# A four-layer graph and expert network on one core: experts in two parts of four graphs, and the second graph layer and the last layer as one stage

## What was changed

- The experts' two parts are of 32 node tiles each (23 and 23 tiles of 512 rows). For the second part, the zero blocks are issued one for each expert tile from tile 12 on, not all together four tiles before the part begins.
- Stages C and D are one stage. In each of its steps every engine does D's work on tile n - 13 and C's on tile n. The order of a step is D then C on PE, and C, D, then the combination and layernorm of a later graph on DVE.
- The aggregate is formed transposed, 512 nodes at a time: `xsC` is the stationary operand and `adjT` the moving one with 512 columns. The transposes of the aggregate fall away. The factor `s_out` now varies along the free axis; it goes through DRAM once and comes back as a broadcast over the partitions, and DVE multiplies the aggregate by it.
- The softplus runs for half a graph at a time, so twice as often with half the elements.
- The routed weights of a tile's expert, both layers (512 KB), come by one DMA for each tile into a ring of four, 64 in all; DVE adds the shared weights in place.

```diff
-TPS = (48, 16)
-T0S = (0, 48)
+TPS = (32, 32)
+T0S = (0, 32)
...
-        def route_end_sp(sp, q):
-            base, end = R0S[q], R0S[q] + E * CAPS[q]
+        def pad_tail(sp, q):
+            end = R0S[q] + E * CAPS[q]
             if q == 0:
-                sp.wait_ge(r_zero, 1)
+                sp.wait_ge(s_bias, 1)
             sp.dma_start(xs_rows[end:end + TS, :].rearrange("(s p) c -> p s c", p=P), zrow).then_inc(r_padded[q], 16)
+        def pad_expert(sp, q, e):
+            low = R0S[q] + e * CAPS[q]
             sp.wait_ge(r_pad, q + 1)
-            for e in range(E):
-                low = base + e * CAPS[q]
-                first = sp.value_load(pad[0:1, q, e:e + 1], min_val=low, max_val=low + CAPS[q] - TS)
-                sp.dma_start(xs_rows[bass.ds(first, TS), :].rearrange("(s p) c -> p s c", p=P), zrow).then_inc(r_padded[q], 16)
+            first = sp.value_load(pad[0:1, q, e:e + 1], min_val=low, max_val=low + CAPS[q] - TS)
+            sp.dma_start(xs_rows[bass.ds(first, TS), :].rearrange("(s p) c -> p s c", p=P), zrow).then_inc(r_padded[q], 16)
...
+        PAD_AT = 12
...
-                    if j == N0S[1] - 4:
-                        route_end_sp(sp, 1)
+                    if j == PAD_AT:
+                        pad_tail(sp, 1)
+                    if PAD_AT < j <= PAD_AT + E:
+                        pad_expert(sp, 1, j - PAD_AT - 1)
...
+        D_TR, D_O, D_H = 7, 1, (4, 5, 6)
+        LAG_C = MAIN + 12
+        D_START = LAG_C + 1
+        LAST = D_START + T + LAG_D
...
+            for step in range(MAIN, LAST + 1):
+                tile, d = at_step(step, T), d_tile(step)
+                if (t := tile(MAIN + 5)) and t.g + 2 < B:
+                    i = t.n % TB
+                    if i % HALF == 0:
+                        sp.wait_ge(c_agg, halves_of(t.g) + i // HALF + 1)
+                    sp.dma_start(adjT[:, slot_of(t.g), i], in_ap["adjT"][t.g + 2, :, i]).then_inc(c_adj[slot_of(t.g)][i // HALF], 16)
+                if (t := tile(MAIN + 9)) and t.n % TB == 0 and t.g + 2 < B:
+                    sp.wait_ge(c_scale, halves_of(t.g) + 2)
+                    load_factors(sp, t.g + 2)
+                if t := d(1):
+                    at_least(sp, d_h[L1], t.n - (WRR - 1))
+                    e = sp.value_load(route[0:1, t.n:t.n + 1], min_val=0, max_val=E1 - 1)
+                    sp.dma_start(wr[:, t.n % WRR], in_ap["wr"][:, :, bass.ds(e, 1)].rearrange("p l a h -> p l (a h)")).then_inc(d_wr[t.n % WRR], 16)
...
+                dve.wait_ge(c_agg, half + 1)
+                dve.wait_ge(c_sb[t.g % 2], 16 * (t.g // 2 + 1))
+                at_least(dve, c_pre, t.n - TB + HALF)
+                V.tensor_tensor(aggTs[:, h], ps[:, C_AGG], sB[:, t.g % 2, h * HALF * D:(h + 1) * HALF * D], ALU.mult).then_inc(c_scale, 1)
...
+        def emit_cd_dve(step):
+            emit_c_dve(at_step(step, T))
+            emit_d_dve(d_tile(step))
+            emit_front_dve(at_step(step, T))
...
+        def emit_front_act(tile):
+            S, act = nc.scalar, nc.scalar
+            if (t := tile(FRONT + 1)) and t.n % TB >= 6:
+                h = t.n % TB - 6
+                act.wait_ge(c_tr, halves_of(t.g) + h + 1)
+                at_least(act, c_pre, (t.g - 1) * TB)
+                S.copy(xnT[:, t.g % 2, h * HALF * D:(h + 1) * HALF * D], ps[:, C_TR]).then_inc(c_tc, 1)
+            if (t := tile(FRONT)) and t.n % TB == 6:
+                par, n0 = t.g % 2, t.n - 6
+                act.wait_ge(c_xn, t.g + 1)
+                at_least(act, c_agg, halves_of(t.g - 1))
+                if t.g == 0:
+                    act.wait_ge(c_factors, 1)
+                for k in range(TB):
+                    ins = S.activation(xsC[:, par, k], xnC[:, k], ACT.Copy, scale=s_in[:, n0 + k:n0 + k + 1])
+                ins.then_inc(c_xs, 1)
...
+                S.activation(soft[:, h], ps[:, C_O0 + h], ACT.Abs).then_inc(c_exp, 1)
+                act.wait_ge(c_exp, 2 * half + 1)
+                S.activation(soft[:, h], soft[:, h], ACT.Exp, scale=-1.0).then_inc(c_exp, 1)
+            if (t := tile(MAIN + 10)) and t.n % HALF == 0:
+                half = t.n // HALF
+                act.wait_ge(c_exp, 2 * half + 2)
+                S.activation(soft[:, half % 2], soft[:, half % 2], ACT.Ln, bias=1.0).then_inc(c_ln, 1)
...
+        def emit_cd_act(step):
+            emit_front_act(at_step(step, T))
+            emit_d_act(d_tile(step))
+            emit_soft_act(at_step(step, T))
...
-                    for m in range(TB):
-                        mm = M.matmul(ps[:, t.s % 2, 0:D], adjT[:, 1 - par, i, m * P:(m + 1) * P], xsC[:, par, m],
-                                      start=(m == 0), stop=(m == TB - 1))
...
+                if j == 0:
                     pe.wait_ge(c_xs, t.g + 1)
-                    at_least(pe, c_q, t.n - 1)
-                    pe.wait_ge(c_adj[1 - par], graph_loads(t) * (TB * 16))
-                    if t.n == 0:
-                        pe.wait_ge(b_zt, NT)
-                        pe.wait_ge(b_f32, NT)
-                    for m in range(TB):
-                        mm = M.matmul(ps[:, t.s % 2, 0:D], adjT[:, 1 - par, i, m * P:(m + 1) * P], xsC[:, par, m],
-                                      start=(m == 0), stop=(m == TB - 1))
+                    pe.wait_ge(c_adj[slot_of(t.g)][h], (t.g // 2 + 1) * (HALF * 16))
+                    at_least(pe, c_scale, half)
+                agg = ps[:, C_AGG].rearrange("p (i q) -> p i q", i=HALF)
+                for m in (2 * j, 2 * j + 1):
+                    mm = M.matmul(agg, xsC[:, par, m], adjT[:, slot_of(t.g), h * HALF:(h + 1) * HALF, m * P:(m + 1) * P],
+                                  start=(m == 0), stop=(m == TB - 1))
...
-                    M.transpose(ps[:, 2 + t.s % 2, 0:D], xnC[:, par, i], ident[:])
-                    M.transpose(ps[:, 2 + t.s % 2, D:2 * D], qC[:, t.s % 2], ident[:]).then_inc(c_tr, 1)
...
+                M.matmul(o, xnT[:, par, i * P:(i + 1) * P], wsn[:, 0], start=True, stop=False)
+                M.matmul(o, aggTs[:, h, j * P:(j + 1) * P], wsn[:, 1], start=False, stop=True).then_inc(c_pre, 1)
+            if (t := tile(FRONT)) and t.n % TB >= 6:
+                h = t.n % TB - 6
+                pe.wait_ge(c_xn, t.g + 1)
+                if t.g == 0 and h == 0:
+                    pe.wait_ge(c_stc, 1)
+                at_least(pe, c_tc, halves_of(t.g) + h)
+                at_least(pe, d_zt, d_transposes_until(t.n + FRONT))
+                for k in range(HALF):
+                    mm = M.transpose(ps[:, C_TR, k * P:(k + 1) * P], xnC[:, h * HALF + k], ident[:])
+                mm.then_inc(c_tr, 1)
+        def emit_cd_pe(step):
+            emit_d_pe(d_tile(step))
+            emit_c_pe(at_step(step, T))
...
-                    e = dve.value_load(route[0:1, t.n:t.n + 1], min_val=0, max_val=E1 - 1)
-                    if t.n == 0:
-                        dve.wait_ge(d_wr[l], 16 * TB)
-                    at_least(dve, d_h[l + 1], t.n - 1)
-                    V.tensor_tensor(weff[l][:, t.s % 2], wrv[l][:, bass.ds(e, 1)].rearrange("p a c h -> p (a c) h"),
-                                    ws[:, l * HB:(l + 1) * HB], ALU.add).then_inc(d_weff[l], 1)
+                    k = t.n % WRR
+                    if l == 0:
+                        dve.wait_ge(d_wr[k], 16 * (t.n // WRR + 1))
+                    w = wr[:, k, l].rearrange("p (c h) -> p c h", c=HB)
+                    V.tensor_tensor(w, w, ws[:, l * HB:(l + 1) * HB], ALU.add).then_inc(d_weff[l], 1)
...
+        def merged(emit_cd):
+            for step in range(C_BEGUN, LAST):
+                emit_cd(step)
```

## What the kernel has to compute

```python
x = x + gnn0(layernorm(x), adj)     # (eps*x + adj@x) @ W1 -> rmsnorm -> silu -> @ W2
x = x + moe(layernorm(x))           # 8 experts, the best 2 of each node, gelu, hidden 256
x = x + gnn1(layernorm(x), adj)     # below
x = x + ffn1(layernorm(x))          # below

def gnn1(x, adj):
    xn = (x - mu) * rsqrt(var + LN_EPS) * gamma + beta
    A_norm = s_out[:, :, None] * adj * s_in[:, None, :]       # s = rsqrt of column and row sums
    neighbor = einsum('bij,bjf->bif', eye - A_norm, xn)
    return softplus(xn @ W_self + neighbor @ W_neigh)

def ffn1(x, route_id, ...):          # one route_id for each tile of 128 nodes
    h = relu(x @ Wi.T + bi)
    for l in range(2):               # Wr[l, e] and Ws[l] are 256 x 256
        h = relu(h @ Ws[l].T + bs[l] + h @ Wr[l, route].T + br[l, route] + h)
    return h @ Wo.T + bo
```

## Where the time went without the edit

| quantity | value |
|---|---|
| median of three runs | 918.04 us |
| time of the profiled execution | 920.08 us |
| span of the profiled execution | 918.2 us |
| mean granted TensorE clock | 0.96 of full speed |
| busy: PE, PEld | 814.0 us (89%), 735.5 us (80%) |
| busy: DVE, ACT, POOL | 635.3 us, 566.1 us, 485.1 us |
| DMA | 142.13 MB, mean 155 GB/s |
| first matmul of the experts (L772) | 347.1 us |
| first aggregate matmul of the second graph layer (L1073) | 534.6 us |
| first matmul of the last layer's routed part (L1202) | 729.8 us |

### One profiled run, no edit

One profiled execution on the slowest core, in us unless ns is written; L12 is line 12 of the kernel. 1 busy time (PEld: TensorE's weight loads), 2 busy tenths in 40 slices (PEclk: granted clock), 3 DMA queues, 4 the chain that ended last, 5 costly groups with the idle time before them and its releaser, 6 DMA issues.

```text
span 918.2 us, 24494 instructions
## 1 busy us (share of the span) xinstructions
PE 814.0 (89%) x7496; PEld 735.5 (80%) x7496; DVE 635.3 (69%) x2220; ACT 566.1 (62%) x1304; POOL 485.1 (53%) x696
## 2 busy tenths in 40 slices
PE   1999998999999977889599887989889899999997
PEld 1788886888878865667477687989889799999997
DVE  4558887788787886787477945555654477777773
ACT  1646775777767655667468523646446777777775
POOL 1315787888888665593005677777770242222220
PEclk9989998999999997999899998989989999999999
DMA  9640614245050235677878769868766400101011
GB/s 368 284 184 2 275 48 185 70 173 205 33 225 30 87 113 161 201 236 234 250 209 226 202 230 326 250 200 245 213 200 207 122 2 2 48 2 47 2 48 47
DMA packets 90419, 142.13 MB, mean 155 GB/s; under 512 B 9812, under 2 KB 72788, under 8 KB 88244
## 3 DMA queue, kind: packets, MB, share of 16 engines
q1 hardware_dynamic: 82100, 123.78, 39.9%
q0 software_dynamic: 8192, 16.79, 6.2%
HBM read 105.15 MB, written 29.36 MB: 146 GB/s over the span
## 4 chain that ended last, share of the span: by engine, by line
PE 51%; POOL 19%; DVE 13%; issue 10%; DMA 3%; ACT 2%; SPq 2%; DVEq 0%; POOLq 0%; ACTq 0%
PE ps L1202 12%; POOL work L941 9%; PE ps L784 5%; PE ps L1489 5%; PE ps L800 5%; POOL expert_rows L541 4%; PE ps L1190 3%; PE ps L1212 3%; PE ps L1511 3%; PE ps L1073 3%; PE ps L1499 2%; PE ps L772 2%; DMA x<-in_x 2%; POOL work L1408 1%; PE ps L1505 1%
## 5 line engine op out<-in xcount | busy, mean ns | idle before, releaser
L541 POOL DMA_INDIRECT expert_rows<-work x128 | 135.4, 1058 | 46.1 <-issue 26.2
L941 POOL DMA_INDIRECT work<-expert_out,work x128 | 133.3, 1041 | 43.7 <-issue 37.0
L1489 PE MATMUL ps<-work,adjT 128*128 128x129 f32 x1024 | 134.1, 285 | 13.1 <-DVE work L1293 13.1
L1489 PEld LDWEIGHTS ps<-work,adjT 128*128 128x128 f32 x1024 | 124.9, 198 | 13.1 <-issue 13.1
L1073 PE MATMUL ps<-work,adjT 128*128 128x128 f32 x1024 | 131.7, 285 | 0.0
L1073 PEld LDWEIGHTS ps<-work,adjT 128*128 128x128 f32 x1024 | 126.7, 202 | 0.0
L1202 PE MATMUL ps<-work 128*128 128x128 f32 x1024 | 125.9, 276 | 0.0
L1202 PEld LDWEIGHTS ps<-work 128*128 128x128 f32 x1024 | 120.4, 193 | 0.0
L1127 DVE TENSOR_TENSOR work<-adjT,ws 128x512 f32<-128x512 f32 x128 | 88.3, 691 | 46.0 <-PE ps L1202 45.3
L1174 ACT ACTIVATE work<-ps,btab 128x128 f32<-128x128 f32 x256 | 80.1, 363 | 43.1 <-PE ps L1202 40.3
L812 ACT ACTIVATE adjT<-ps,eb 128x512 f32<-128x512 f32 x92 | 58.2, 684 | 56.7 <-PE ps L784 56.5
(11 more groups left out here) (191 smaller groups left out, 1794.2 us busy)
## 6 DMA issues: line engine op xcount, KB each, us to landing
adjT<-in_adjT SPq DMA_DIRECT2D x65, 512.0 KB, 5.6
adjT<-in_adjT SPq DMA_DIRECT2D x7, 4096.0 KB, 14.0
adjT<-expert_rows SPq DMA_DIRECT2D x46, 256.0 KB, 3.1
expert_out<-work SPq DMA_DIRECT2D x46, 256.0 KB, 3.4
adjT<-in_wr SPq DMA_DIRECT2D x16, 512.0 KB, 3.5
work<-ew SPq DMA_DIRECT2D x46, 128.0 KB
expert_rows<-work SPq DMA_DIRECT2D x18, 256.0 KB, 2.3
out<-x SPq DMA_DIRECT2D x4, 1024.0 KB, 3.8
```

Of the source, the lines that this page charges most:

```text
L541: G.indirect_dma_start(xs_rows, bass.IndirectOffsetOnAxis(slot[:, ring, k, i:i + 1], 0), zhl[:, ring, i, :], None).then_inc(r_scat[phase(t ...
L941: G.indirect_dma_start(yg[:, par, i, k, :], None, y_rows[q], bass.IndirectOffsetOnAxis(places[:, par, i, k:k + 1], 0)).then_inc(c_gath[par ...
L1489: mm = M.matmul(ps[:, t.s % 2, 0:D + 1], adjT[:, p, i, m * P:(m + 1) * P], xn[:, p * TB + m, :], start=(m == 0), stop=(m == TB - 1))
```

## Timing with the edit

Run time went down by 1.5%.

The changed kernel takes 902.75 us (median of four runs, 901.87 to 905.96), the kernel before 917.81 us (four runs). The ratio is 0.9845, with a 95% interval of 0.9821 to 0.9868: about 14 us faster (15 by the medians). The forecast was 870 us, 850 to 900. The profiled execution has a span of 900.9 us, against 918.2.

A forecast was written before the change was run, and what follows sets the result against it. The prediction took PE to bound the merged steps, with gathers hidden: experts to 511 us, then 40 for the start, 263 for joint steps, 14 for ACT delays and 45 for the end gave 873, put at 870 us, range 850 to 900.

The forecast's parts named there:

- PE bounds the joint steps: Merged stage: POOL's gathers and adjacency loads hide under D's matmuls; 51 joint steps at 5.15 us give 263 us.
- The stalls were put at 14 us: Merged stage: 14 us for steps where ACT's scaling of eight tiles and the softplus make it later than PE.
- The routed weights' DMA, 10 MB a graph: Merged stage: DMA must bring 10 MB per graph in 41 us, about 245 GB/s, near what C moved.
- the experts end near 511 us: Expert stage: it ends near 511 us instead of 534.
- the stall at the border of the parts: Between the experts' parts: zero blocks issued one per tile from tile 12 remove about 16 us of PE standing still.
- earlier gathers: Last expert tiles: first-part rows complete eight tiles earlier, so graph 0's gathers no longer hold them up, 7 us.
- 13 steps at either end, 85 us together: Merged stage's ends: first 13 steps without D take 40 us, last 13 tiles and the drain 45 us.
- the forecast's own prices: Merged stage: 40 us for the first 13 steps, 5.15 us a joint step plus 14 us in all, 2.85 us a D tile.
- a sum of 873: Whole kernel: experts to 511 us, then 40, 263, 14 and 45 us; 873 us, put at 870.
- not slower: Whole kernel: chances of 0.92 for faster, 0.02 for the same and 0.06 for slower.
- The rival: Joint steps: engines' fixed orders chain the layers, each step takes ACT's heaviest, about 7 us; 953 us, slower at 0.06.

## Afterwards

### Why the gain was 15 us and not 48

**The main cause.** Putting the two layers side by side hides about 48 us of waits, and the new forms that it came with cost about 37 us. Begun one after the other, the same code took 952.6 us against 902.8, and from the first aggregate matmul of the graph layer to the end it was 420.4 us against 372.6. But in that run the second graph layer took 217 us, where the kernel before needed 195, and the last layer 203 us, where it was 188. The new forms are a single aggregate bank that DVE scales, the adjacency loaded half a graph at a time, a softplus for each half graph and routed weights by a DMA for each tile. With the adjacency loads of six graphs and most of the routed weights' left out as well (a single run, 932.9 us), the graph layer took 200.4 us: 16.7 of its 21.9 us of loss are the loads'. The experts gave 6.3 us in the profiled executions; three other executions with the same expert code have 1.4 to 3.5 us. So 918.2 - 6.3 + 21.9 + 14.9 - 47.8 = 900.9 us, the span. Of the 31 us between the forecast and that span, 17 lie in the experts.

**Right: PE bounds the joint steps,** those in which a tile of each layer is worked on. The forecast was 5.15 us a step with the gathers hidden. Measured are 5.06 us in an undisturbed step, with PE busy 20.00 of 20 us between 640 and 660 us, and 5.25 us in the mean of 47 steps. The stalls were put at 14 us and blamed on ACT. With the table loads of the softplus left out, the 47 steps took 240.1 us instead of 246.6, so 6.5 us of stalls were theirs, about half of the 14. The trace shows how they reach PE: the last layer's transpose needs the PSUM bank that ACT has still to copy out for the graph layer, and that copy stands behind the table load and the logarithm; PE waits five times, 6.3 us in all. The routed weights' DMA, 10 MB a graph with all other traffic, did not bind: 252 GB/s at a share of 0.79, and no stall on it in these steps.

**Wrong: the experts end near 511 us.** They ended at 528.3 us; the forecast's 23 us, 16 for the stall at the border of the parts and 7 for earlier gathers, were 6.3. This is the largest miss, 17 us. The last matmuls before the stall were read to end at 441.2 us. That is the last one on the chain of waits; PE's timeline of the kernel before has two more tiles there:

```profile
447.20 1.50 PE L800 MATMUL ps<-work,adjT 128*128 128x128 f16 x24
457.26 1.03 PE L772 MATMUL ps<-ident,adjT 128*128 128x128 f16 x8 [8.56 <-DMA adjT<-expert_rows]
```

By the starts of the expert tiles (512 rows each) the gap was 12.6 us where 3.1 are normal, and 2.4 more at the lower clock (0.58 from 457 to 463 us), 12 us in all, of which the change removed 11.4. The zero blocks behind each expert's rows were taken to cost nothing once they are issued one for each expert tile. They cost 7.4 us between tiles 15 and 21, since each is issued by the queue that also loads the tiles' rows, and those rows then land late. With all of them issued together again, four tiles before the second part, the kernel took 909.6 us, by the ratios 5.9 us more than with the blocks spread. And the early gathers did not shorten the last expert tiles: from tile 28 to the graph layer's first aggregate it was 71.8 us before and is 75.1, where 7 us less were forecast. With the old split of 48 and 16 node tiles it is 77.1 us, and that kernel took 907.7 us with an interval that overlaps the changed kernel's, so the split's worth lies between nothing and 4 us. In the sum, 4.6 us are missing at the border, 7.4 at the blocks and 10.3 at the gathers, and 5.7 us were gained elsewhere among the first 26 tiles, unforeseen.

**Wrong: 13 steps at either end, 85 us together.** A tile's routed matmuls come four steps after its first operation, so 17 tiles of each layer run alone, and 47 together. Cut in that way, the forecast's own prices give 52 us for the start, 255 for the middle and 57 for the end (40 x 17/13; 47 x 5.42; 17 x 2.85 + 8, all in us). Measured are 59.7, 246.6 and 66.3 us. The start loses to a wait that the forecast didn't see: the aggregate has one bank, DVE scales it, and DVE stands at graph 1's gathers, which POOL holds back until graph 0's variance. PE waits 11.1 us, and in the window of 540 to 560 us its granted clock is 0.69 of full speed on the mean, between its two levels of 1.2 and 2.4 GHz. With those gathers issued earlier, the start took 50.3 us and the kernel 897.9 us. At the end, with the last layer alone, the steps are short, and ACT's softplus for half a graph stands before the relus of the next tile and before DVE's residual add. The chain of waits of the changed kernel shows such a place:

```profile
846.92 0.91 ACT L1141
847.83 0.39 issue
848.21 0.64 ACT work L1141
848.88 0.69 DVE work L1043
849.57 0.20 DVE x L1207
849.77 0.14 issue
849.91 0.68 PE ps L1285 x4
```

The table load (L1141) and the logarithm run first, then DVE's softplus add, then its residual add, and only then PE's output matmul. A tile there takes 3.6 us; without the table loads it took 3.3, and with the last layer alone 3.09. The forecast had 2.85 as in the kernel before; what keeps the tiles at 3.3 us without the table loads was not separated. ScalarE's timeline in the changed kernel has the load itself:

```profile
561.14 0.60 ACT L1135 ACTIVATE work<-ps 128x512 f32<-128x512 f32 x1 [1.81 <-PE ps L1187]
561.76 1.28 ACT L1137 ACT_TABLE_LOAD   x1
563.05 0.63 ACT L1137 ACTIVATE work<-work 128x512 f32<-128x512 f32 x1
```

The Trainium skill, page "ScalarE: Activation LUTs", section "What ACT_TABLE_LOAD costs", gives 1283 ns for the load, and the trace agrees; the drain of about 1380 ns that the section adds isn't seen here, the activation begins 0.01 us after the load's end. Four loads for each graph, two more than before, make 2.6 us of ACT more for each graph.

**Adding up.** 870 us was a sum of 873, rounded. The experts' end is 17.3 us later, the start of the merged stage 7, the end 10, the middle 8 earlier by the same prices, with 2 us from the recut: about 901 us, the span measured.

**Right: not slower.** The rival, in which every joint step lasts as long as ACT's heaviest, 7 us, did not come about: the 47 joint steps took 5.25 us in the mean. How the heavy steps of ACT are made up for was not looked into, beyond the five short waits above.

**Still open:** what makes 10 of the last layer's 15 us when it runs alone (its loads account for 6 of them), what the last 5 us of the graph layer's loss are, why the expert tiles behind tile 28 did not get faster, and why the first expert tiles start 3.6 us earlier, which happens with either split.

### What to carry to other kernels

Before two stages are merged, price the new form of each stage alone as well as the overlap: here 37 us of slower forms stood against 48 us of overlap. Count how many steps after its first operation a tile's heavy work comes, since that is how much of each stage runs alone, and look there for an in-order engine that waits for one stage's data while it holds up the other's. Read where a stall begins from the engine's own timeline and not from the chain of waits, which leaves out work that nothing waited for. Small transfers moved off a stall still take their place in the queue that issues them.

### What the runs showed of the hardware

- Gathers of 64 KB landed 2.5 us after issue with the adjacency loads left out (two places of the chain of waits; 6.0 and 6.3 in two others), 4.2 us in the kernel before (at 614 us; 6.2 at 543 us), and 7.8 to 8.8 us in five places between 588 and 700 us with the layers one after the other, where those loads came in fours. The Trainium skill, page "DMA: Bandwidth & Descriptors", section "Latency and other measured facts", says that HBM's access latency is 0.2 us in the mean and 2 us at high load; the direction agrees, and the growth here is larger, if it is the load's alone.
- A float32 matmul with 512 moving columns took 0.885 us (1.77 us for two), four of 128 columns 0.896 us: for the same number of columns the time is the same within 1%.
- One zero block (256 KB) took the queue about 1.15 us, also with nothing to wait for: in the run with the blocks together six are issued from 418.1 to 423.9 us. The DMA instruction itself is 0.37 to 0.39 us of it, and reading the block's address into a register 0.43 us.
